# Sixteen tiles written out, and the first block's products on 64-row halves

**Trace summary.** The page is one execution under the profiler, slowest core; times in us unless marked ns, Lnnn a source line. Parts: engine busy times, 40 slices in busy tenths (PEclk is TensorE's granted clock), DMA queues, the critical chain, the costliest instruction groups (busy, mean ns, idle before and its releaser), DMA issues.

```text
span 1058.9 us, 23118 instructions
## 1 busy us (share of the span) xinstructions
PE 994.0 (94%) x8532; PEld 753.9 (71%) x8532; DVE 569.3 (54%) x1260; ACT 311.9 (29%) x541; POOL 304.6 (29%) x547
## 2 busy tenths in 40 slices
PE   1579989999999899999999999989999999999998
PEld 1447856868686776858687786858687686868694
DVE  5678864636364454626464464636455363646443
ACT  3455642322222322312232232312232232222211
POOL 2221225150514215150422415150331515051020
PEclk9999999999999999999999999999999999999999
DMA  9750413030302103030200203030020303030000
GB/s 207 257 180 1 161 36 105 4 105 2 108 2 69 41 4 105 4 106 1 89 20 16 94 4 105 2 108 1 27 81 4 107 4 105 1 108 2 12 21 20
DMA packets 28145, 64.27 MB, mean 61 GB/s; under 512 B 5893, under 2 KB 9166, under 8 KB 28046
## 3 DMA queue, kind: packets, MB, share of 16 engines
q1 hardware_dynamic: 20350, 34.47, 10.3%
q0 software_dynamic: 7168, 28.32, 8.0%
q10 hardware_dynamic: 528, 0.00, 0.0%
HBM read 50.98 MB, written 11.80 MB: 59 GB/s over the span
## 4 chain that ended last, share of the span: by engine, by line
PE 88%; issue 5%; DVE 3%; ACT 1%; POOL 1%; DMA 1%; POOLq 0%; SPq 0%; ACTq 0%; DVEq 0%
PE gu_ps L1332 42%; PE d_ps L1353 22%; PE gu_ps L1343 7%; PE h_ps L1264 5%; PE o_ps L1276 3%; PE o_ps L1387 2%; PE h_ps L1305 1%; PE d_ps L1358 1%; PE o_ps L1388 1%; PE d_ps L1249 1%; PE h_ps L1306 1%; PE h_ps L1315 1%; DMA x<-in_x 1%; PE x_ps L1289 1%; PE h_ps L1289 1%
## 5 line engine op out<-in xcount | busy, mean ns | idle before, releaser
L1332 PE MATMUL gu_ps<-xT,w_gu 128*128 128x256 f16 x4224 | 521.3, 273 | 0.3 <-issue 0.2
L1332 PEld LDWEIGHTS gu_ps<-xT,w_gu 128*128 128x128 f16 x4224 | 400.1, 98 | 65.2 <-issue 19.7
L1353 PE MATMUL d_ps<-dn,act_t 128*128 128x512 f16 x1056 | 238.4, 379 | 2.2 <-ACT act_t L755 2.2
L747 ACT ACTIVATE th<-gu_ps,u_gu 128x256 f32<-128x256 f32 x176 | 81.5, 471 | 381.6 <-PE gu_ps L1343 381.5
L1353 PEld LDWEIGHTS d_ps<-dn,act_t 128*128 128x128 f16 x1056 | 101.4, 98 | 116.7 <-issue 2.4
L1059 DVE SCALAR_TENSOR_TENSOR silu<-th,gu_ps 128x256 f32<-128x256 f32 x176 | 73.8, 419 | 201.8 <-ACT th L747 201.8
L1343 PE MATMUL gu_ps<-tT,b_gu 128*128 128x128 f16 x1408 | 136.9, 219 | 12.6 <-issue 11.2
L1343 PEld LDWEIGHTS gu_ps<-tT,b_gu 128*128 128x128 f16 x1408 | 108.4, 98 | 21.7 <-issue 12.0
L1062 DVE SCALAR_TENSOR_TENSOR act<-gu_ps,u_gu,silu 128x256 f32<-128x256 f32 x176 | 85.2, 484 | 6.2
L571 POOL PARTITION_ALL_REDUCE a_max<-a_max x16 | 5.6, 351 | 263.6 <-DVE a_max L1068 263.6
L1100 DVE SCALAR_TENSOR_TENSOR o_tile<-d_ps,a_exp,x 128x512 f32<-128x512 f32 x32 | 24.0, 751 | 102.3 <-PE d_ps L1358 102.3
(11 more groups left out here) (193 smaller groups left out, 962.6 us busy)
## 6 DMA issues: line engine op xcount, KB each, us to landing
x<-in_x SPq DMA_DIRECT2D x32, 256.0 KB, 4.2
out<-o_tile SPq DMA_DIRECT2D x32, 256.0 KB, 2.0
b_up_tab<-bg_out SPq DMA_DIRECT2D x8, 352.0 KB, 3.2
wgu_st<-in_L_cond_W_down SPq DMA_DIRECT2D x2, 1376.0 KB, 7.7
wgu_st<-in_L_cond_W_gate SPq DMA_DIRECT2D x1, 2560.0 KB, 14.2
wgu_st<-in_L_cond_W_up SPq DMA_DIRECT2D x1, 2560.0 KB, 13.8
dn<-in_L_cond_A_down SPq DMA_DIRECT2D x1, 1376.0 KB, 6.6
w_gu<-in_L_cond_B_gate SPq DMA_DIRECT2D x1, 1280.0 KB
```

The source lines that it names most:

```text
L747: nc.scalar.activation(th[:, (t.par + c) % 2, :], gu_ps[(t.par + c) % 2][:, 0, :], ACT.Tanh, scale=u_gu[t.par][:, 0:1].bitcast(F32)).then_ ...
L1332: nc.tensor.matmul(bank[:, g, :], w_gu[:, h, i, cols_f], xT[t.par][:, j, h, :], start=h + k == 0, stop=False)
L1353: nc.tensor.matmul(d_ps[s][:, :], act_t[:, i, c, s * P:(s + 1) * P], w_dn[:, c, j, :], start=first and k == 0, stop=False)
```

**Starting point.**

| what | us |
|---|---|
| median of 3 runs | 1060.87 (1060.04 to 1062.96) |
| the profiled execution | 1060.64 |
| its span | 1058.9 |
| TensorE matmul busy | 994.0 (94%) |
| TensorE weight load busy | 753.9 (71%) |
| VectorE busy | 569.3 (54%) |
| ScalarE busy | 311.9 (29%) |
| GpSimd busy | 304.6 (29%) |
| mean granted clock of TensorE | 0.995 |

**Reference program.**

```python
# first block: per batch a 32 -> 64 -> 32 network over the channels
xm = x * (channel < channel_counts[:, None])[:, :, None]
h = gelu(einsum('bct,bch->bht', xm, W_sess[session_ids]) + b_sess[session_ids][:, :, None])
out0 = (einsum('bht,hs->bst', h, W2) + b2[None, :, None]) * tmask     # W2: 64 x 32
x = x + out0
# second block: gated MLP, 512 -> 1376 -> 512, each product with a rank-16 adapter of the batch
gate = x @ W_gate.T + 0.5 * (x @ A_gate[b].T) @ B_gate[b].T
up   = x @ W_up.T   + 0.5 * (x @ A_up[b].T) @ B_up[b].T
act  = silu(gate) * up
x = x + act @ W_down.T + 0.5 * (act @ A_down[b].T) @ B_down[b].T
```

**Change tried.** All five engines now write out all tiles (the loop of six passes is gone). In `hidden` each of the two banks is made from 64 rows of the weights and of `x` instead of 128, rows 0 to 63 for bank 0 and rows 64 to 127 for bank 1, and the products of the two banks alternate. The number of matmuls stays at six in each call.

```diff
-        def over_tiles(eng, step):
+        def over_tiles(step):
             last = TILES // 2 - 1
-            step(Tile(0, 0), True, True)
-            step(Tile(0, 1), True, True)
-            with eng.Fori(1, last) as pair:
+            for pair in range(last):
                 for par in range(2):
                     step(Tile(pair, par), True, True)
             step(Tile(last, 0), True, False)
             step(Tile(last, 1), False, False)
...
             def hidden(t, s):
...
-                for k in range(2):
-                    for n, (i, j) in enumerate(PARTS):
-                        mm = nc.tensor.matmul(h_ps[k][:, :], w[:, i, 2 * k:2 * k + 2, :].rearrange("p b h -> p (b h)"),
-                                              x[:, j, :], start=n == 0, stop=n == len(PARTS) - 1)
-                    mm.then_inc(h_ready, 1)
+                for n, (i, j) in enumerate(PARTS):
+                    for k in range(2):
+                        rows = slice(k * HID, (k + 1) * HID)
+                        mm = nc.tensor.matmul(h_ps[k][:, :], w[rows, i, 2 * k:2 * k + 2, :].rearrange("p b h -> p (b h)"),
+                                              x[rows, j, :], start=n == 0, stop=n == len(PARTS) - 1)
+                        if n == len(PARTS) - 1:
+                            mm.then_inc(h_ready, 1)
```

More of the change, by code:

```diff
@@ L470, in step @@
                         load_x(Tile(t.pair + 1, t.par), s)
-            over_tiles(sp, step)
+            over_tiles(step)
             for s in range(SPT):
@@ L657, in step @@
                     gather_w_sess(after)
-            over_tiles(pool, step)
+            over_tiles(step)
         @block.scalar
@@ L835, in step @@
                 td_hi(t)
-            over_tiles(sc, step)
+            over_tiles(step)
         @block.vector
@@ L1200, in step @@
                     output(t, s)
-            over_tiles(dve, step)
+            over_tiles(step)
         @block.tensor
@@ L1450, in step @@
                 down(t, has_next)
-            over_tiles(pe, step)
+            over_tiles(step)
 _INS = ["x", "itok_B_0_7", "itok_B_2182_4065", "itok_B_2_6", "_lenS", "L0_cond_W_sess", "L0_cond_b_sess", "L0_cond_W2",
```

**Forecast.** The prediction took TensorE to bound the kernel where both parts act. From 1060.9 us it took 17 us for the loop and 19 us for the first block's row halves, giving 1025 us, range 1014 to 1040 us.

**Outcome.** Run time went down by 2.8%.

The kernel after took 1029.89 us (median of 4 runs, 1026.46 to 1036.06) against 1060.45 us before (4 runs); the ratio is 0.9718, with a 95% interval of 0.9676 to 0.976. The profiled execution took 1029.14 us, with a span of 1027.3 us.

The account below looks back on a forecast made before the run.

Parts of the forecast that it names:

- TensorE bounds the kernel: Where both parts act: TensorE busy 94% of the span, 88% of the chain; time off it ends almost one for one.
- six holes of 14.3 us: Loop: TensorE idle with no releaser, five times ahead of gate/up LoRA products, once ahead of x's; 11.2 and 3.1 us.
- The sixth hole: Ahead of a LoRA product of x: 3.1 us idle, counted among the loop's six holes for six passes.
- The remark that what was written out showed no such hole: Tiles already written out were said to show no idle time without releaser, so the holes were put down to the loop.
- They come from the loop's jump: Loop: the six holes, 14.3 us together, were taken for its jump, and writing out was to remove them.
- The loop's term: Writing out the loop: 14.3 us of holes plus some 3 us of clock falls, 17 us saved.
- two falls of the clock: Loop: one hole drops the granted clock to 0.83 for 10 us, page slices show a second; 1.7 us each.
- Row halves write different banks and can run side by side: First block: block-diagonal weights need half the rows, so products on different halves can overlap; 192 products cost 55.5 us before.
- The 64-column products of the second layer: Second layer, two column halves, as a hint of overlap: 270 ns each in 617 ns records; full-width ones take 450 ns.
- The weight loads stay as the price: First block: loads of 192 ns each stay, so a pair takes 384 ns instead of 566; 96 pairs save 17 us.
- 19 taken: First block's term: 19 us saved, between 17 us with loads as the price and 27 us with loads hidden.
- The other side: Longer five-engine stream puts a 2.4 us hole in every tile, row halves don't overlap: 1085 us; slower given 0.03.

**Why the prediction was right.**

The main cause, shown: written out, the kernel loses five holes of TensorE behind its own jumps back, worth 17.7 us with what follows them, and the first block's products on two row halves run side by side (six in 0.96 us instead of 1.64), worth 14.0 us. The traces give 31.8 us over the tiles, and the median fell from 1060.45 to 1029.89 us, where 1025 us (1014 to 1040) was forecast.

Three lines that the steps below rest on: from the timeline before, from its windows (length, busy time of PE, PEld, DVE, ACT and POOL, granted clock, DMA share, GB/s), and the weight loads' group after.

```profile
67.02 0.37 PE L1305 MATMUL h_ps<-ag_g,xT 128*128 128x256 f16 x1 [3.06 <-issue]
...
700.00:764.00 64.00, 60.48 (x516) 45.57 (x515) 30.52 (x70) 16.06 (x29) 18.76 (x34) 0.97 0.14 46
...
L1264 PEld LDWEIGHTS h_ps<-x_in,w_in 64*128 64x128 f32 x168 | 13.6, 184 | 16.8 <-issue 9.7 <-DVE x_in L976 4.5
```

- *TensorE bounds the kernel, so time comes off one for one.* True within the tiles: a tile without a jump went from 58.78 to 57.70 us, nearly the same in tile after tile. Not true in the first 164 us: there the products' busy time fell from 7.9 to 5.2 us, and the end of tile 0 moved by 0.20 us. TensorE waits there for loads of weights, for VectorE's and GpSimd's first tiles, and the time saved was waited instead. In tile 1, too, the saving went into a wait: TensorE waited 2.5 us for `x_in` from VectorE instead of 1.0.
- *The idle time with no releaser is six holes of 14.3 us, one to a pass.* Five, of 11.2 us: a loop of six passes jumps back five times. The sixth hole, 3.1 us, lies ahead of the adapter's product with x, 67 us into the kernel and before the loop begins (first line above). It stood in every kernel, with loop or without, at 3.1 us and once at 2.5. The remark that what was written out showed no such hole was wrong for this one.
- *They come from the loop's jump.* Shown for the five: with TensorE alone written out the kernel took 1043.95 us (one run) without them, as with all engines written out (1044.63), where the kernel before took 1064.07; with three passes of four tiles instead of six of two there were two places with holes instead of five, and 12 us were gained.
- *The loop's term is 17 us, with two falls of the clock of 1.7 us each.* 17.7 us. 11.2 us are the holes and 3.4 us two stretches at 1.2 instead of 2.4 GHz, each behind a hole; 1.2 us are short gaps behind the jump (0.21 us ahead of the next five calls, 0.22 us once). Some 2 us remain. By an estimate most of that are the ends of records: products of 128 columns start 56 ns apart in records of 219 ns, so that a stop costs some 0.16 us more than the idle time it shows, and two stops behind each of five jumps make 1.6 us. That the size was right is in part luck: the 3.1 us of the sixth hole, which stayed, stood in for about as much that had no term. The second fall can't be read from the page, whose slices show the clock as 9 throughout; it shows in the mean clock of 0.97 over a tile with a jump (second line above). The Trainium skill, in "Runtime: NRT & Kernel Launch", section "Instruction fetch mechanics", says that a taken jump outside the pages at hand has to fetch its target before work goes on; the traces agree in that the holes go with TensorE's jumps, last 1.5 to 3.3 us in the kernel before, and stay away where TensorE's tiles are written out. They come 31 products behind the jump in the loop of six passes, and not right at it. That it is the fetch was not tried by itself.
- *Row halves write different banks and can run side by side.* Shown: with both banks made from the same 64 rows the call was back at 1.65 us, and with the halves it is 0.96 to 0.97 us. The 64-column products of the second layer, two column halves of a bank, were a fair hint: the busy time for one was 270 ns in records of 617.
- *The weight loads stay as the price, 192 ns each, so a pair costs 384 ns and the row halves save 17 us, at most 27; 19 taken.* This is the step that missed, by its mechanism and by its size: 14.0 us. The loads of the two halves run side by side as well (13.6 us of busy time for 168, 81 ns each; third line above), and but for the first ones of a call each starts while a product is running. A product on one half starts 229 ns behind the one before it, and a load of 184 ns fits into that. A pair of products costs 321 ns instead of 384. The busy time of all products fell by 23.3 us. Of these 2.7 us are in the early calls and 1.4 in the next tile's calls during tile 1, where the time was waited instead. Another 1.4 us are in two calls of before that fell into the stretches at 1.2 GHz (2.08 and 2.63 us instead of 1.64), and so were in the loop's term already. The other 17.8 us are 1.37 us in each of 13 tiles, and the way from 128-row work to 64-row work and back takes back 0.30 us a tile, 3.9 us, which leaves the 14.0. With the same 64 rows for both banks, where nothing runs side by side, that price shows by itself as a tile of 59.08 us instead of 58.78. That 19 came within 5 us of 14.0 is luck: the price of the loads isn't there, and the change between 128 and 64 rows, the time waited in the first two tiles and the clock counted twice weren't in the sum.
- *The other side: a longer stream of instructions makes holes in every tile.* None came: after the change TensorE has no idle time by issue but the early 3.1 us.

The order of the products, which the change also turned, was worth nothing: with the three of one bank written first the kernel took 1030.65 us, and the trace shows the same pairs. The Trainium skill, in "TensorE: Matmul & The Clock Gate", section "The mechanism", says of matmuls on tiles of the array that they start and end in program order, with no reordering. The trace of the kernel with three of one bank first disagrees across row halves: the first product of rows 64 to 127 starts 10 ns behind the first of rows 0 to 63 and 325 ns ahead of the second, which stands before it in the program, and in the compiled program too. The measurement decides.

The two parts were not worth the same in every company. The row halves alone, with the loop kept, brought some 8.5 us (1052.98 us against 1064.07, ratio 0.992). In that kernel's trace four of the five holes came with a fall of the clock, where in the trace of before two did, and the five tiles with a jump took 22.7 us beyond their neighbours instead of 17.7. One trace of each doesn't show whether the shorter calls bring that about.

**What to carry to other kernels.**

Where a matrix product has a block-diagonal weight, cut it by rows so that the blocks lie on different row halves and banks; here six products took 0.96 us instead of 1.64. Count against that a price at each change between 128-row and 64-row work, 0.30 us a tile here, and no price for weight loads that lie under running products. Count the jumps back of the bounding engine, one less than the passes; each cost 2 to 5 us with a body of two tiles, and writing out that engine alone was enough. See at what time an idle stretch lies before putting it down to the loop. Time saved ahead of the first full tile is worth nothing if that stretch waits for loads.

**What the runs showed of the hardware.**

- A matmul on rows 64 to 127 starts 10 ns behind one on rows 0 to 63 even when two more of rows 0 to 63 stand between them in the program (with three of one bank written first). Steps on one row half: 335 and 229 ns; six products take 0.97 us.
- 64 rows instead of 128 don't shorten a product: six on one half took 1.65 us, six on 128 rows 1.63 to 1.67.
- The first weight load of a 64-row call starts 148 ns behind the last 128-row matmul's start, where a 128-row load of the same type started 1 ns behind it; at the return to 128 rows the next load starts 322 ns behind the last matmul's start instead of 235.
- The falls of the granted clock to its lower level behind the first 160 us each came with an idle time of TensorE, of 1.5 to 3.3 us: two in the loop of before (3.4 us each), four in the kernel with the row halves alone (one of them 6.8 us long), two in the kernel with both banks on the same rows (waits for `x_in` of 1.8 and 2.2 us), none in the kernels with TensorE's tiles written out and 128-row products. Not every such idle time has one: three of the five holes of before had none, nor had the wait of 2.5 us for `x_in` in the kernel after.
